# Attention scores of a fused attention and mixture-of-experts block: q and k products in 64-row halves, two heads in two row tiles, one ring of PSUM bank pairs

## What was changed

The nine products become eight on 64 rows and a ninth apart. Two heads stand on the two halves of the 128 partitions, so that each matmul of 64 rows has its own row tile and its own bank of a pair. The maxima take the eight products alone (one matmul for a head, two for a pair of heads). The scores for exp take a second matmul for each head, which adds the ninth product and the maximum from 64 rows of `q_low` and `k_low` into the same bank. Maxima and scores share one ring of three bank pairs in the order of `ring_order`: an item waits until the item three places before it has been read. The reduction takes 1024 columns at a time. A slot's order on TensorE becomes: maxima pair, scores of the first pair of heads, maxima pair, the work of other batches, the product with v of the slot before, scores of the second pair. The parts are stored in DRAM once for every product and loaded without repetition, and the loops over batches are unrolled in every engine's program.

```diff
-ROWS = PARTS * PARTS * DH
-KROWS = 96
+PAIRS = GRP // 2
+HALF = P // 2
+PRODUCTS = HALF // DH
+MAXES = PAIRS * QB
+RING = 3
...
-BEFORE_PV = {(0, 1), (0, 2), (0, 3), (2, 2), (2, 3), (3, 0), (3, 1), (3, 2)}
...
+def ring_order():
+
+
+    for v in range(2):
+        for i in range(MAXES):
+            yield "max", v, i
+    for s in range(UNITS):
+        for kc in range(QB):
+            if s + 2 < UNITS:
+                yield "max", s + 2, 2 * kc
+            yield "exp", s, PAIRS * kc
+            if s + 2 < UNITS:
+                yield "max", s + 2, 2 * kc + 1
+            yield "exp", s, PAIRS * kc + 1
+
+
+ITEMS = list(ring_order())
+PLACE = {item: n for n, item in enumerate(ITEMS)}
...
-        q_parts = nc.dram_tensor("q_parts", (B, NG, PARTS, GRP * DH, S), BF16).ap()
-        k_parts = nc.dram_tensor("k_parts", (B, NG, PARTS, GRP * DH, S), BF16).ap()
+
+        q_rows = nc.dram_tensor("q_rows", (B, PRODUCTS, NG, GRP * DH, S), BF16).ap()
+        k_rows = nc.dram_tensor("k_rows", (B, PRODUCTS, NG, GRP * DH, S), BF16).ap()
...
@@ -120,12 +140,16 @@
         parts = sb("parts", [P, 2, 2, PARTS, S], BF16)
 
 
-        qs = sb("qs", [KROWS, NG, GRP, S], BF16)
-        ks = sb("ks", [KROWS, NG, GRP, S], BF16)
+
+
+        qs = sb("qs", [P, NG, PAIRS, S], BF16)
+        ks = sb("ks", [P, NG, PAIRS, S], BF16)
+        q_low = sb("q_low", [P, 2, NG, PAIRS, S], BF16)
+        k_low = sb("k_low", [P, 2, NG, PAIRS, S], BF16)
         vs = sb("vs", [P, NG, QB, GRP, HW])
-        negm = sb("negm", [P, 2, QB, GRP])
-        negm_r = sb("negm_r", [P, QB, GRP])
-        negm_p = sb("negm_p", [P, QB, PARTS, GRP], BF16)
+        negm = sb("negm", [P, 2, QB, 2, PAIRS])
+        negm_r = sb("negm_r", [P, QB, 2, PAIRS])
+        negm_p = sb("negm_p", [P, QB, 2, PARTS, PAIRS], BF16)
         mrow = sb("mrow", [PARTS * GRP, S], BF16)
         probs = sb("probs", [P, 2 * GRP, S])
         oT = sb("oT", [P, NG, S])
...
+        def banks_of(item):
+
+            at = 2 * (PLACE[item] % RING)
+            return slice(at, at + 2)
+
+        def wait_banks(eng, item):
+
+            n = PLACE[item] - RING
+            if n < 0:
+                return
+            kind, unit, i = ITEMS[n]
+            if kind == "max":
+                eng.wait_ge(sm["max_used"], MAXES * unit + i + 1)
+            else:
+                eng.wait_ge(sm["exp_ok"], PAIRS * QB * unit + i + 1)
...
-            def store_parts(b, par, units, signal):
-
-                for g in units:
-                    for side, to in ((0, q_parts), (1, k_parts)):
-                        sp.dma_start(to[bass.ds(b, 1), g].rearrange("o t c n -> c (o t) n"),
-                                     parts[GRP * DH * g:GRP * DH * (g + 1), par, side]).then_inc(signal, 16)
...
+            def times(t):
+                return PARTS if t < PARTS - 1 else PARTS - 1
+
+            def store_parts(b, par, first, last, signal):
+
+                rows_ = slice(GRP * DH * first, GRP * DH * last)
+                n = GRP * DH * (last - first)
+                for t in range(PARTS):
+                    sp.dma_start(q_rows[b, PARTS * t:PARTS * t + times(t), first:last].rearrange("m g c n -> (g c) m n"),
+                                 parts[rows_, par, 0, t, :].rearrange("c (o n) -> c o n", o=1)
+                                 .to_broadcast([n, times(t), S])).then_inc(signal, 16)
+                for u in range(PARTS):
+                    sp.dma_start(k_rows[b, u:u + PARTS * (times(u) - 1) + 1:PARTS, first:last]
+                                 .rearrange("m g c n -> (g c) m n"),
+                                 parts[rows_, par, 1, u, :].rearrange("c (o n) -> c o n", o=1)
+                                 .to_broadcast([n, times(u), S])).then_inc(signal, 16)
...
-                for t in range(PARTS):
-                    r = slice(t * PARTS * DH, (t + 1) * PARTS * DH)
-                    sp.dma_start(qs[r, g].rearrange("r j n -> r (j n)"),
-                                 q_parts[bass.ds(b, 1), g, t].rearrange("o (d j) n -> o d (j n)", d=DH)
-                                 .to_broadcast([PARTS, DH, GRP * S])).then_inc(loaded[g], 16)
-                sp.dma_start(ks[0:ROWS, g].rearrange("r j n -> r (j n)"),
-                             k_parts[bass.ds(b, 1), g].rearrange("o u (d j) n -> o (u d) (j n)", d=DH)
-                             .to_broadcast([PARTS, PARTS * DH, GRP * S])).then_inc(loaded[g], 16)
+                for half in range(2):
+                    for to, of in ((qs, q_rows), (ks, k_rows)):
+                        sp.dma_start(to[HALF * half:HALF * (half + 1), g].rearrange("r j n -> r (j n)"),
+                                     of[b, :, g].rearrange("m (d h j) n -> m d h (j n)", d=DH, h=2)[:, :, half])\
+                          .then_inc(loaded[g], 16)
+
+            def load_low(b, first, last, signal):
+
+                for half in range(2):
+                    r = slice(HALF * half, HALF * half + DH)
+                    for to, of, m in ((q_low, q_rows, PARTS * (PARTS - 1)), (k_low, k_rows, PARTS - 1)):
+                        sp.dma_start(to[r, b % 2, first:last].rearrange("r g j n -> r g (j n)"),
+                                     of[b, m, first:last].rearrange("g (d h j) n -> d h g (j n)", d=DH, h=2)[:, half])\
+                          .then_inc(signal, 16)
...
-                for a in range(PARTS):
-                    sp.dma_start(qs[ROWS + a:ROWS + a + 1, g, :, :], mrow[GRP * a:GRP * (a + 1), :])\
+                for half in range(2):
+                    r = HALF * half + DH
+                    n = PARTS * PAIRS
+                    sp.dma_start(q_low[r:r + PARTS, v // NG % 2, g, :, :], mrow[n * half:n * (half + 1), :])\
                       .then_inc(mrow_in[g], 16)
...
-            with sp.Fori(1, B - 2) as b:
-                slots(b, False, False, True, True)
-            slots(B - 2, False, False, False, True)
-            slots(B - 1, False, True, False, False)
+            for b in range(1, B):
+                slots(b, False, b == B - 1, b < B - 1)
...
-            def maximum(v, par, j, qb):
-                n = GRP * QB * v + QB * j + qb
-                if j == 0 and qb == 0 and not (isinstance(v, int) and v < 2):
+            def maximum(v, i):
+                if i == 0 and v >= 2:
                     dve.wait_ge(sm["nm_ok"], v - 1)
-                dve.wait_ge(sm["max_ok"], n + 1)
-                V.tensor_reduce(negm[:, par, qb, j:j + 1], ps[:, 4 + qb % 2, :], AX.X, ALU.max, negate=True)\
-                 .then_inc(sm["max_used"], 1)
+                dve.wait_ge(sm["max_ok"], MAXES * v + i + 1)
+                V.tensor_reduce(negm[:, v % 2, i % QB, :, i // QB], ps[:, banks_of(("max", v, i)), :],
+                                AX.X, ALU.max, negate=True).then_inc(sm["max_used"], 1)
...
-                        dve.wait_ge(sm["max_ok"], n + 2)
-                        bank = n % 6
-                        V.tensor_reduce(negm[:, v, 2 * half_:2 * half_ + 2, j], ps[:, bank:bank + 2, :],
-                                        AX.X, ALU.max, negate=True).then_inc(sm["max_used"], 2)
-            slots(0, True, False, True)
-            with dve.Fori(1, B - 2) as b:
-                slots(b, False, False, True)
-            slots(B - 2, False, False, False)
-            slots(B - 1, False, True, False)
+                for i in range(MAXES):
...
                 k = GRP * (kc % 2) + 2 * jp
-                A.activation(probs[:, k:k + 2, :], ps[:, 2 * jp:2 * jp + 2, :], ACT.Exp, scale=SCALE)\
+                A.activation(probs[:, k:k + 2, :], ps[:, banks_of(("exp", s, PAIRS * kc + jp)), :], ACT.Exp, scale=SCALE)\
                  .then_inc(sm["exp_ok"], 1)
...
-            def maximum_scores(v, g, j, qb):
-                n = GRP * QB * v + QB * j + qb
-                if not (isinstance(n, int) and n < 2):
-                    pe.wait_ge(sm["max_used"], n - 1)
-                T.matmul(ps[:, 4 + qb % 2, :], qs[:, g, j, P * qb:P * (qb + 1)], ks[:, g, j, :],
-                         start=True, stop=True).then_inc(sm["max_ok"], 1)
-
-            def scores(s, g, kc, j):
-                n = 2 * QB * s + 2 * kc + j // 2
-                if j % 2 == 0 and not (isinstance(n, int) and n < 2):
-                    pe.wait_ge(sm["exp_ok"], n - 1)
-                last = T.matmul(ps[:, j, :], ks[:, g, j, P * kc:P * (kc + 1)], qs[:, g, j, :],
-                                start=True, stop=True)
-                if j % 2:
-                    last.then_inc(sm["pair_ok"], 1)
+            pe.wait_ge(sm["consts"], 3)
+
+            def maximum_scores(v, i):
+                g, j, qb = v % NG, i // QB, i % QB
+                wait_banks(pe, ("max", v, i))
+                at = banks_of(("max", v, i)).start
+                for half in range(2):
+                    r = slice(HALF * half, HALF * (half + 1))
+                    last = T.matmul(ps[:, at + half, :], qs[r, g, j, P * qb:P * (qb + 1)], ks[r, g, j, :],
```

(179 more changed lines are left out.)

46 lines of the change are left out of this document (17 added, 29 removed).

## The computation

```python
def _L0_attn_ref(z, ln_w, ln_b, W_qkv, b_qkv, W_proj, b_proj):
    zn = (z - mu) / jnp.sqrt(var + 1e-05) * ln_w + ln_b
    qkv = (zn @ W_qkv + b_qkv).reshape(b, n, 3, H, DH)
    q, k, v = (qkv[:, :, i].transpose(0, 2, 1, 3) for i in range(3))
    scores = jnp.einsum('bhqd,bhkd->bhqk', q, k) / sqrt(DH)
    attn = jax.nn.softmax(scores, axis=-1)
    msa = jnp.einsum('bhqk,bhkd->bhqd', attn, v)
    out = msa.transpose(0, 2, 1, 3).reshape(b, n, d) @ W_proj + b_proj
    return z + out
# x = layernorm(z + attention(z)); then top-1 of 8 experts (128 -> 512 -> 128, gelu), weighted:
# out = layernorm(x + (x + weight * expert(x)))
```

## Baseline

| what | before |
|---|---|
| median of three runs | 625.81 us |
| span of the profiled execution | 623.9 us |
| TensorE busy | 544.2 us (87%) |
| VectorE busy | 455.1 us (73%) |
| ScalarE busy | 398.0 us (64%) |
| GpSimd busy | 262.7 us (42%) |
| maxima reductions, L709 | x480, 315.0 us |
| exp, L1026 | x256, 252.2 us |
| chain of waits: TensorE, DMA, VectorE, "issue" | 69%, 7%, 7%, 6% of the span |
| DMA moved | 40.96 MB in 32495 packets |

### Its profile

How to read it: one execution, slowest core, us unless ns; L and a number is a source line. 1 busy time by engine, 2 the same in 40 slices (tenths; PEclk the granted TensorE clock), 3 DMA queues, 4 the chain that set the end, 5 groups by cost and what they waited for, 6 DMA issues and landing times.

```text
span 623.9 us, 12254 instructions
## 1 busy us (share of the span) xinstructions
PE 544.2 (87%) x3353; PEld 255.5 (41%) x3354; DVE 455.1 (73%) x1069; ACT 398.0 (64%) x662; POOL 262.7 (42%) x534
## 2 busy tenths in 40 slices
PE   3458999959999999999999999999999943999960
PEld 1212223323434344343434334433333233999950
DVE  8568887938788878878887887888786143777750
ACT  2302677737877786777678677767667812788850
POOL 6300322223555436455633644522240433277774
PEclk9855999979999999999999999999999965999995
DMA  6313113831131113112211411131110003121200
GB/s 158 81 57 106 45 52 104 252 105 50 46 90 58 46 41 115 53 49 67 80 42 39 116 54 52 53 98 41 43 55 2 0 18 86 37 70 56 63 35 15
DMA packets 32495, 40.96 MB, mean 66 GB/s; under 512 B 6158, under 2 KB 24769, under 8 KB 32460
## 3 DMA queue, kind: packets, MB, share of 16 engines
q1 hardware_dynamic: 29612, 36.05, 19.1%
q0 software_dynamic: 2272, 4.24, 2.0%
q10 hardware_dynamic: 576, 0.27, 0.1%
HBM read 28.64 MB, written 11.51 MB: 64 GB/s over the span
## 4 chain that ended last, share of the span: by engine, by line
PE 69%; DMA 7%; DVE 7%; issue 6%; POOL 5%; SPq 3%; ACT 2%; POOLq 0%; DVEq 0%; ACTq 0%
PE ps L1224 19%; PE ps L1205 19%; PE ps L1212 16%; DVE negm L709 3%; DMA out<-oT,out_number 2%; PE ps L1242 2%; PE ps L1462 2%; PE ps L1301 2%; PE ps L1231 1%; PE ps L1471 1%; POOL out L613 1%; PE ps L1272 1%; DMA ks<-k_parts 1%; DMA k_parts<-parts 1%; POOL frstd L601 1%
## 5 line engine op out<-in xcount | busy, mean ns | idle before, releaser
L709 DVE TENSOR_REDUCE negm<-ps 128x1 f32<-128x512 f32 x480 | 315.0, 688 | 75.8 <-PE ps L1205 74.1
L1026 ACT ACTIVATE probs<-ps 128x1024 f32<-128x1024 f32 x256 | 252.2, 1021 | 116.5 <-PE ps L1212 115.6
L1205 PE MATMUL ps<-ks,qs 96*128 96x512 bf16 x480 | 184.5, 389 | 12.7 <-DMA qs<-mrow 7.1
L1212 PE MATMUL ps<-qs,ks 96*128 96x512 bf16 x512 | 154.3, 385 | 0.2
L1224 PE MATMUL ps<-probs,vs 128*32 128x512 f32 x1024 | 137.3, 608 | 0.2 <-ACT probs L1026 0.2
L1205 PEld LDWEIGHTS ps<-ks,qs 96*128 96x128 bf16 x480 | 46.2, 98 | 169.7 <-DVE negm L709 141.4
L507 POOL CAST negm_p<-negm 128x16 bf16<-128x16 f32 x32 | 6.2, 195 | 148.1 <-DVE negm L709 121.8
L1212 PEld LDWEIGHTS ps<-qs,ks 96*128 96x128 bf16 x512 | 49.7, 99 | 44.9 <-ACT probs L1026 5.0
L1136 ACT ACTIVATE rest<-ps,probs 128x128 f32<-128x128 f32 x156 | 44.9, 381 | 12.5 <-PE ps L1462 12.3
L613 POOL DMA_INDIRECT out<-oT,out_number x36 | 37.2, 1033 | 15.6 <-issue 11.1
L1462 PE MATMUL ps<-rest,probs 128*128 128x128 f32 x312 | 42.8, 282 | 0.3 <-issue 0.3
(11 more groups left out here) (177 smaller groups left out, 610.9 us busy)
## 6 DMA issues: line engine op xcount, KB each, us to landing
qs<-q_parts SPq DMA_DIRECT2D x96, 96.0 KB
ks<-k_parts SPq DMA_DIRECT2D x32, 288.0 KB
q_parts<-parts SPq DMA_DIRECT2D x32, 96.0 KB, 2.3
k_parts<-parts SPq DMA_DIRECT2D x32, 96.0 KB, 2.4
probs<-routed SPq DMA_DIRECT2D x39, 65.0 KB, 1.8
x_sb<-z SPq DMA_DIRECT2D x8, 256.0 KB, 5.4
w_sb<-w SPq DMA_DIRECT2D x1, 2048.0 KB, 9.6
qs<-mrow SPq DMA_DIRECT2D x96, 4.0 KB
```

The lines of the kernel that those rows point to most:

```text
L709: V.tensor_reduce(negm[:, par, qb, j:j + 1], ps[:, 4 + qb % 2, :], AX.X, ALU.max, negate=True)\
L1026: A.activation(probs[:, k:k + 2, :], ps[:, 2 * jp:2 * jp + 2, :], ACT.Exp, scale=SCALE)\
L1205: T.matmul(ps[:, 4 + qb % 2, :], qs[:, g, j, P * qb:P * (qb + 1)], ks[:, g, j, :], start=True, stop=True).then_inc(sm["max_ok"], 1)
L1212: last = T.matmul(ps[:, j, :], ks[:, g, j, P * kc:P * (kc + 1)], qs[:, g, j, :], start=True, stop=True)
```

## On the chip

Slower: a run takes 8.1% more time than it did.

The kernel took 676.25 us (674.92 to 677.9, four runs) against 626.04 us before: a ratio of 1.0808, 95% interval 1.079 to 1.0826. It is 8% slower; the forecast was 634 us, 606 to 662.

A forecast was written before the change was run, and what follows sets the result against it. TensorE's stream was taken as the bound, in a new serial loop: a steady batch 16 x 3.0 + 8.5 = 56.5 us, 12 us lost over six, 2 gained in the first, 1 or 2 lost at the start; 634 us, range 606 to 662.

The forecast's parts named there:

- The direction: Whole kernel: slower than before, chance 0.58; faster by over 0.3% had 0.34, within 0.3% 0.08.
- 12 us for six batches: Steady batches: 56.5 us and perhaps 0.5 more, 2 us over the 54.9 before, times six.
- The bare loop: Slot without other batches' work: exp 1.02, release 0.1, maxima pair 0.3, product with v 0.9, scores 0.6; some 3.0 us.
- The two row tiles: Score matmuls on TensorE: run at once, removing two of eight places of about 0.22 us; if not, over 660 us.
- The other batches' work: Work ahead of the product with v: all adds to the serial loop, about 8.5 us a batch.
- The first and the last batch: Ends of the run: the first batch gains 2 us; no separate term for the last.
- VectorE's saving off the path: Reductions on VectorE: four of 688 ns against two of some 1.2 us a slot, a saving off the path.
- The start: Before the steady slots: the start and the storing of more rows may lose 1 or 2 us.

## Afterwards

### Why the prediction was wrong

The direction held, the size did not: 634 us (606 to 662) was forecast, a loss of 8 us, and 676.25 us was measured, a loss of 50. The forecast's own terms (12 us for six batches, 2 us gained in the first, 1 or 2 lost at the start) add to about 637 us; the text doesn't say where the other 3 us went.

**Main cause.** In the changed kernel the scores of the second head pair stand, on TensorE, behind the other batches' work and the product with v, and that product needs the exp of the second pair of the slot before. Whatever TensorE waits for between the exp and the scores is added to the slot in full. Moving those scores alone in the old kernel, with its own banks and 96-row matmuls, raised the time from 625.7 to 698.8 us, in part by waits for 512-column reductions that the changed kernel doesn't have. Keeping the new layout, stores, loads and unrolled loops but going back to the old order, banks and 512-column reductions gave 624.2 us. The order can't simply be undone while the shared ring stays: with the second scores ahead of the product again, the time was still 664.9 us, because three pairs of banks make them wait about 0.7 us in every slot for the reduction of the same slot's first maxima pair.

A steady batch takes 65.0 us against 55.2 before, where the forecast had about 57; batches 2 to 5 alone lose 39 us, batches 1 to 6 together 44 where 12 were forecast.

**The bare loop: right.** It was put together as exp, release, maxima pair, product with v and two-step scores, some 3.0 us; slots without other work take 3.04 us. The two row tiles did run at once: each pair of 64-row matmuls took a place of 0.22 us, as one matmul of 96 rows did before. The Trainium skill says in its page TensorEngine Tiling (Array Packing), Key Properties, that tiles run independently and can load weights and multiply in parallel. By these 0.22 us the trace agrees.

**The other batches' work: the step that failed.** The prediction let that work add about 8.5 us a batch, the time of its matmuls, and perhaps 0.5 us more for copies on ScalarE; it put waits for VectorE at nothing. The work adds 65.0 - 16 x 3.04 = 16.4 us. Of this the matmuls' own time is, by difference, about what was forecast. The missing part is what they wait for: 14.4 us in a stretch of 120 us, about 7.8 us a batch, for the residual sum and the first gate step on VectorE, the row of maxima and the copies on ScalarE. Those small results stand behind a 1.22 us reduction or a 1.02 us exp in the program of their engine: in one slot TensorE waits 0.84 us for a residual sum of 0.28 us. In the old order TensorE had issued both pairs' scores by then, and no wait of a matmul for such a result is listed in the same stretch of the kernel before. Moving only the residual sums and the first gate step ahead of the reduction on VectorE brought 676.25 down to 659.8 us, and two slots from 4.19 to 3.3 us. That the waits count, and not only the matmuls' own time, was also seen when the work was moved ahead of the second maxima pair: slots with ready transposes fell from 3.63 to 3.09 us, those with waits grew from 4.19 to 4.50, and the kernel took 690.1 us, 14 us more than with the change as it was.

**The first and the last batch: a wrong sign and a term left out.** The prediction counted a loss of 2 us in each of six batches, a gain of 2 us in the first and nothing in the last. The first lost 3.2 us (57.1 against 53.8): its bare slots of 3.14 us fell to 3.04, but those with other work grew (3.69 to 4.45), as in the steady batches. The last took 49.8 us instead of 40.5, so 9.3 us were lost. Some 3.7 of them are in its first slots, which still hold maxima and other work. The other 5.6 are in its last two units, which have no maxima ahead: most of their slots took 1.96 to 2.41 us before and 2.72 after (3.04 less a maxima pair), so the loop through exp binds there too. TensorE's timeline near the end of the changed kernel shows the product waiting for the exp and the next scores behind it:

```profile
527.94 1.06 PE L1276 MATMUL ps<-probs,vs 128*32 128x512 f32 x8 [0.16 <-ACT probs L1073]
...
528.94 0.39 PE L1262 MATMUL ps<-qs,ks 64*128 64x512 bf16 x2
```

**VectorE's saving off the path: right.** A 1024-column reduction took 1.22 us against two of 0.69, and all reductions of the run from 315.0 + 18.4 = 333.4 to 308.8 us; no gain from it shows in the time. VectorE was busy 80 of 120 us where it had been busy 101, and its idle time before the reductions rose from 18.7 to 40.3 us. The Trainium skill's page TensorEngine Tiling (Array Packing), PSUM Bottleneck, warns that tiling speeds TensorE but not the emptying of PSUM. The trace agrees for ScalarE: an exp of 1024 columns took 1.02 us before and after. What held TensorE here was when these engines released banks and results, more than how much work they had.

**The start: wrong in sign.** A loss of 1 or 2 us for storing more rows was forecast; the first product with v starts 8.4 us earlier (54.85 against 63.21). The cause wasn't tried.

**Still open.** The wide reduction was not tried apart from the ring. With four banks kept for exp, only two are left for the maxima, one 1024-column item with nothing beside it; that kernel wasn't run. How the 41 us between the old-order kernel with the ring (664.9) and without (624.2) divide between the ring and the wide reduction is not settled. The two act together in the wait of 0.7 us. Nor is it settled how much of the waits for VectorE's small results is owed to the width of the reduction: with the same late scores in the old kernel, whose reductions take 0.69 us, no wait for a residual sum is listed.

### What to carry to other kernels

When a stage is reordered, write down the loop through the engines that one iteration now closes, and put into it each wait of the work that stands in it, not only that work's own duration. In this kernel TensorE's waits for small results cost little as long as the other engines' next inputs were already issued. When they were not, a slot grew by the whole wait: taking away a wait of 0.84 us made it 0.88 us shorter. So issue what feeds the others first, and place small results that it waits for ahead of long reductions. A ring of banks shared by two consumers ties each to the other's latency (0.7 us in every slot here, with the scores issued early): look at which item must be read before a bank is free again, and by whom.

### What was unexpected of the hardware and the kernel

In the kernel before, the first slots of batch 1 hold a wait of 7.15 us on TensorE for the transfer of the maxima row into `qs`, one slot of 12.16 us in place of about 3.1:

```profile
131.79 0.61 PE L1205 MATMUL ps<-ks,qs 96*128 96x512 bf16 x1 [7.15 <-DMA qs<-mrow]
```

It is in no slot of the changed kernel, nor of the one with the new layout and the old order and banks (3.59 us there). The old-order kernel with the new layout has slower steady batches than the kernel before (57.2 against 55.2 us) and nearly the same total (624.2 against 625.7 us), since this wait and 6.5 us of the start are gone. Which part of the change removes them was not tried.
